# Routing most of the tokens inside the last attention block, and gathering expert outputs in expert order

**Profile.** One profiled execution on the slowest core, in us unless ns is written; L12 is line 12 of the kernel. 1 busy time (PEld: TensorE's weight loads), 2 busy tenths in 40 slices (PEclk: granted clock), 3 DMA queues, 4 the chain that ended last, 5 costly groups with the idle time before them and its releaser, 6 DMA issues.

```text
span 3805.3 us, 76891 instructions
## 1 busy us (share of the span) xinstructions
PE 3591.1 (94%) x24444; PEld 3230.7 (85%) x24444; DVE 2450.4 (64%) x4998; ACT 2170.5 (57%) x5217; POOL 1479.0 (39%) x1929
## 2 busy tenths in 40 slices
PE   7999998899999999999999999999999999968994
PEld 5777775899999899999989999998999999857993
DVE  5666674666666666666666666666666666664554
ACT  4888894555555555555555555555555555525772
POOL 4778797222222332222233222223322222226555
PEclk9999999999999999999999999999999999979997
DMA  9690000200110110011011001101110011027886
GB/s 353 261 315 1 35 1 23 79 28 28 36 41 28 68 46 28 28 36 41 28 68 41 32 28 33 44 28 68 40 33 28 28 44 33 23 91 248 283 281 199
DMA packets 99018, 302.00 MB, mean 79 GB/s; under 512 B 12080, under 2 KB 12080, under 8 KB 98096
## 3 DMA queue, kind: packets, MB, share of 16 engines
q1 hardware_dynamic: 93744, 283.29, 21.9%
q0 software_dynamic: 5120, 16.78, 1.3%
HBM read 233.45 MB, written 100.66 MB: 88 GB/s over the span
## 4 chain that ended last, share of the span: by engine, by line
PE 86%; issue 4%; DVE 4%; POOL 3%; ACT 1%; DMA 1%; DVEq 0%; SPq 0%; POOLq 0%; ACTq 0%
PE ps L1011 59%; PE ps L1348 9%; PE ps L1131 2%; PE ps L1112 2%; PE ps L1091 2%; PE ps L1132 2%; PE ps L1126 1%; PE ps L1155 1%; PE ps L1450 1%; DVE arena_r L2014 1%; POOL xs_d L988 1%; PE ps L1465 1%; PE ps L1269 1%; ACT arena_r L1640 1%; DVE arena_f L2062 1%
## 5 line engine op out<-in xcount | busy, mean ns | idle before, releaser
L1011 PE MATMUL ps<-arena_r 128*128 128x256 f32 (+3 forms) x17364 | 2696.5, 308 | 42.0 <-DVE arena_r L2014 15.4
L1011 PEld LDWEIGHTS ps<-arena_r 128*128 128x128 f32 (+1 forms) x17364 | 2360.2, 188 | 198.2 <-DVE arena_r L2014 23.3
L1640 ACT ACTIVATE arena_r<-ps 128x512 fp32r<-128x512 f32 (+6 forms) x1608 | 738.2, 476 | 697.1 <-PE ps L1348 377.4
L2014 DVE TENSOR_TENSOR arena_r<-ps,arena_r 128x512 fp32r<-128x512 f32 (+4 forms) x1532 | 792.1, 530 | 508.5 <-ACT arena_r L1640 497.3
L2062 DVE CUSTOM_DVE_ANT_0 arena_f<-ps,arena_f 128x801 f32<-128x801 f32 (+1 forms) x512 | 523.3, 1022 | 259.9 <-PE ps L1011 237.6
L793 POOL CAST arena_r<-arena_f 128x512 fp32r<-128x512 f32 x196 | 121.1, 618 | 1124.8 <-PE ps L1011 965.8
L1348 PE MATMUL ps<-arena_f 128*128 128x128 f32 (+1 forms) x3328 | 505.5, 274 | 39.7 <-DVE arena_r L2014 21.2
L1774 ACT ACTIVATE arena_f<-arena_f 128x1601 f32<-128x1601 f32 x256 | 418.0, 1633 | 129.5 <-DVE arena_f L2066 129.2
L1348 PEld LDWEIGHTS ps<-arena_f 128*128 128x128 f32 (+1 forms) x3328 | 378.7, 140 | 59.4 <-DVE arena_r L2014 31.4
L1640 ACT ACTIVATE arena_r<-arena_f 128x512 fp32r<-128x512 f32 (+1 forms) x749 | 386.4, 538 | 68.5 <-DVE arena_f L2499 35.1
L2088 DVE TENSOR_REDUCE arena_f<-ps 128x1 f32<-128x800 f32 (+1 forms) x256 | 252.1, 990 | 156.7 <-PE ps L1091 153.7
(11 more groups left out here) (176 smaller groups left out, 3113.5 us busy)
## 6 DMA issues: line engine op xcount, KB each, us to landing
xs_d<-arena_f SPq DMA_DIRECT2D x33, 1024.0 KB, 13.9
arena_f<-in_wq SPq DMA_DIRECT2D x66, 512.0 KB, 3.6
arena_f<-in_wo SPq DMA_DIRECT2D x64, 512.0 KB, 3.5
spare<-in_ctx_t SPq DMA_DIRECT2D x32, 800.5 KB, 8.3
arena_f<-in_wg SPq DMA_DIRECT2D x32, 512.0 KB, 4.8
arena_f<-in_wu SPq DMA_DIRECT2D x32, 512.0 KB, 5.7
arena_f<-in_wd SPq DMA_DIRECT2D x32, 512.0 KB, 3.7
arena_f<-xs_d SPq DMA_DIRECT2D x31, 512.0 KB, 4.0
```

The source lines that it names most:

```text
L1011: ins = pe.matmul(dst, left[a], right[c], start=start and n == 0, stop=stop and n == len(parts) - 1)
L1640: return act.activation(dst, src, ACT.Copy, **kw)
L2014: return dve.tensor_tensor(dst, src, raw(hi), ALU.subtract)
```

**Timings so far.**

| what | value |
|---|---|
| median of three runs | 3805.03 us (3804.58 to 3807.69) |
| the profiled execution's own time | 3807.0 us |
| its span in the profile | 3805.3 us |
| PE busy over the span | 3591.1 us (94%) |
| DVE, ACT, POOL busy over the span | 64%, 57%, 39% |
| PE busy in the last attention block, 3262 to 3350 us | 83.33 of 88 us |
| PE busy, 3400 to 3420 us | 5.73 of 20 us, granted clock 0.69 |
| PE busy, 3520 to 3680 us (expert loop) | 160 of 160 us, granted clock 1.00 |
| PE busy, 3760 us to the end | 0 |

**Reference program.**

```python
x = x + L0_xattn(layernorm(x), ctx)
x = x + L0_ffn(layernorm(x))
x = x + L1_xattn(layernorm(x), ctx, mask)      # 32 heads, 8 key/value heads, 1601 keys
h = layernorm(x).reshape(-1, 512)              # 1024 tokens
scores = sigmoid(h @ gate_w.T) + bias          # 16 experts
w, idx = top_k(scores, 4)
w = w / (sum(w) + 1e-20)
for each expert e and the tokens t that chose it:
    out[t] += w[t, e] * ((silu(h[t] @ Wg[e].T) * (h[t] @ Wu[e].T)) @ Wd[e].T)
out += (silu(h @ Sg.T) * (h @ Su.T)) @ Sd.T    # the shared expert
x = x + out
```

**Change tried.** Rows of batches 0 to 2 (`EARLY`, six row tiles of eight) are loaded, normalised, transposed, given their logits, choices and slots, and scattered while the last block of the last batch runs; their transposes, logits and counts take turns in the ring of PSUM banks. The shared expert's gate and up weights are loaded and split there too. The last batch's two row tiles are taken from SBUF after the block, without the reload; their part of the routing stands between the shared expert's products. A token's four choices are now found with the vector engine's max and max-index instructions and then put in expert order, so that the gathers of choice k, for all eight row tiles, wait for a smaller number of stored tiles the smaller k is; the ring for gathered rows has 16 places in place of 8. The buffers are laid out anew to suit.

```diff
 CAP = TOK // QT
 TILES = (TOK * P * TOPK + E1 * (QT * P - 1)) // (QT * P)
 SPARE_TILE = E1 * CAP
-RING1 = 8
+RING1 = 16
+ROW_GROUPS = TOPK - 1 + 5
+EARLY = TOK - QT
 FILLS = 4
-WK = TOPK
...
 
+        ROWS_IN = {t: 3 + t for t in range(EARLY)}
+        ROWS_NORMED = {t: t // 2 for t in range(EARLY)}
+        ROWS_X = {t: 2 + t for t in range(EARLY)}
+        ROOT_READY, LOGITS_AT, CHOICE_AT, PLACES_AT = 9, 9, 11, 14
+        ROUTE = {"X": ROWS_X, "L": {0: LOGITS_AT}, "N": {0: PLACES_AT}}
+        SHARED_HIGHS = {10: 0, 11: 1, 12: 2, 13: 3}
...
-            run(KVH - 1, plan, more, more)
+            run(KVH - 1, plan if more else Plan(ROUTE), more, more)
 
...
+        def tiles_of_experts(n):
+
+            return (TOK * P * TOPK + n * (QT * P - 1)) // (QT * P)
+
+        def row_group(k, t):
+
+            if k < TOPK - 1:
+                return k, TOK
+            return TOPK - 1 + (t // 2 if t < 6 else t - 3), 2 if t < 6 else 1
...
+            def scatter(t):
+
+                for k in range(TOPK):
+                    pool.indirect_dma_start(
+                        out=xs_d.rearrange("r q p c -> (r q p) c"),
+                        out_offset=bass.IndirectOffsetOnAxis(ap=slot_i[:, t, k:k + 1].bitcast(U32), axis=0),
+                        in_=xrow(t), in_offset=None).then_inc(dma_sc[t // EARLY], 16)
...
                     pool.wait_ge(pe_kv, blk * TT + (TT + KV0))
+                    if last_block:
+                        for t in range(EARLY):
+                            row_splits(t)
+                        split_o(1, 0, ld + 64, m + 2, [0])
+                        gu_lows(0, range(4))
+                        pool.wait_ge(dve_slot, 1)
+                        for t in range(SCATTERS_FIRST):
+                            scatter(t)
+                        split_o(1, 0, ld + 64, m + 2, [1])
+                        for t in range(SCATTERS_FIRST, EARLY):
+                            scatter(t)
+                        root_of_rows(EARLY, TOK, m + 5)
+                        number(tile_num, [[1, TILES]], 0, 0)
+                        return
...
+            pool.wait_ge(dve_slot, 2)
+            for t in range(EARLY, TOK):
+                scatter(t)
...
             ys_rows = ys_d.rearrange("r q p c -> (r q p) c")
-            for i in range(2):
-                pool.wait_ge(dma_ys[i], CTX0 + 16 * ((TILES + 1 - i) // 2))
-            for t in range(TOK):
-                for k in range(TOPK):
-                    n = TOPK * t + k
+            for k in range(TOPK):
+                for i in range(2):
+                    pool.wait_ge(dma_ys[i], CTX0 + 16 * ((tiles_of_experts(E1 - TOPK + k + 1) + 1 - i) // 2))
+                for t in range(TOK):
+                    n = TOK * k + t
                     if n >= RING1:
                         pool.wait_ge(dve_sum, WK + n - RING1 + 1)
                     pool.indirect_dma_start(
-                        out=xrow[:, n % RING1, :], out_offset=None, in_=ys_rows,
+                        out=gathered[:, n % RING1, :], out_offset=None, in_=ys_rows,
                         in_offset=bass.IndirectOffsetOnAxis(ap=slot_i[:, t, k:k + 1].bitcast(U32), axis=0),
-                    ).then_inc(dma_row[n % RING1], 16)
+                    ).then_inc(dma_row[row_group(k, t)[0]], 16)
...
+                def route(s, ring_free):
+
+                    for t in placed(ROWS_X, s):
+                        ring_free(("X", t))
+                        x_transposes(t, plan.bank(("X", t)))
+                    if s == LOGITS_AT:
+                        ring_free(("L", 0))
+                        gate_logits(range(EARLY), plan.bank(("L", 0)))
+                    if s == PLACES_AT:
+                        ring_free(("N", 0))
+                        positions(0, EARLY, plan.bank(("N", 0)))
+
+                units(u0_, plan, b, g, next_block if more else None, None if more or g < KVH - 1 else route)
+
+            def x_transposes(t, bank):
+
+                pe.wait_ge(dve_xnat, t + 1)
+                for k in range(KT):
+                    ins = pe.transpose(ps[:, bank, k * P:(k + 1) * P], xrow(t)[:, k * P:(k + 1) * P], ident)
+                ins.then_inc(pe_mx, 1)
+
+            def gate_logits(tiles, bank):
+
+                pe.wait_ge(dma_gate, WDKV0 + 32)
+                for n, t in enumerate(tiles):
+                    pe.wait_ge(act_xg, t + 1)
+                    for k in range(KT):
+                        ins = pe.matmul(ps[:, bank, n * E1:(n + 1) * E1], xnT_g[t][:, k, :], gate_sb[:, k, :],
+                                        start=(k == 0), stop=(k == KT - 1))
+                ins.then_inc(pe_lg, 1)
+
+            def positions(first, end, bank):
+
+                pe.wait_ge(dve_sel, 1 if first == 0 else 2)
+                pe.wait_ge(pool_num, 4)
+                n = (end - first) * E1
+                for i, left in enumerate((tri128, ones)):
+                    ins = pe.matmul(ps[:, bank, i * P:i * P + n], left,
+                                    sel[:, first:end, :].rearrange("p t e -> p (t e)"), start=True, stop=True)
+                ins.then_inc(pe_lg, 1)
...
             shared_up(0)
+            for t in range(EARLY, TOK):
+                x_transposes(t, T[t - EARLY])
+            gate_logits(range(EARLY, TOK), Y)
             shared_up(1)
-            positions()
+            positions(EARLY, TOK, U)
             shared_up(2)
             shared_up(3)
             pe.wait_ge(dve_wl, 2)
...
+                def route(s):
+
+                    for t in placed(ROWS_X, s - 1):
+                        rows_exact(t, plan.bank(("X", t)))
+                    if s == LOGITS_AT + 1:
+                        gate_exps(0, EARLY, plan.bank(("L", 0)))
+                    if s in SHARED_HIGHS:
+                        gu_highs(0, [SHARED_HIGHS[s]])
+
+                units(b * UNITS + g * GRP, plan, b, g, next_block if more else None, route if last_block else None)
+
+            def rows_exact(t, bank):
+
+                act.wait_ge(pe_mx, t + 1)
+                copy(xnT_g[t], ps[:, bank, :].rearrange("p (k s) -> p k s", s=P)).then_inc(act_xg, 1)
...
+                def route(s):
+
+                    for t in placed(ROWS_NORMED, s):
+                        row_normed(t)
+                    if s == CHOICE_AT:
+                        choices(0, EARLY)
+                    if s == PLACES_AT + 1:
+                        places(0, EARLY, plan.bank(("N", 0)))
+
+                units(u0_, plan, b, g, next_block if more else None, route if last_block else None)
...
+            def choices(first, end):
+
+                n = end - first
+                part = slice(first, end)
+                dve.wait_ge(act_lg, 1 if first == 0 else 2)
+                if first == 0:
+                    dve.wait_ge(dma_gate, WDKV0 + 32)
+                    dve.wait_ge(pool_num, 4)
+                link(B, dve.tensor_scalar(sc[:, part, :], sc[:, part, :], 1.0, None, ALU.add))
+                link(B, dve.reciprocal(sc[:, part, :], sc[:, part, :]))
+                link(B, dve.tensor_tensor(sc[:, part, :], sc[:, part, :], strided(bias_sb, 0, (0, n), (1, E1)),
+                                          ALU.add))
+                for t in range(first, end):
+                    ins = dve.max(out=best[:, t, :], in_=sc[:, t, :])
+                link(B, ins)
+                for t in range(first, end):
+                    ins = dve.max_index(out=best_i[:, t, :].bitcast(U32), in_max=best[:, t, :], in_values=sc[:, t, :])
+                link(B, ins)
+                link(B, dve.tensor_scalar(e_of_k[:, part, :], best_i[:, part, 0:TOPK].bitcast(U32), -1.0, float(E1),
+                                          ALU.mult, ALU.add))
+                link(B, dve.tensor_tensor(picked[:, part], strided(e_down, 0, (0, n), (0, TOPK), (1, E1)),
+                                          strided(e_of_k, first, (TOPK, n), (1, TOPK), (0, E1)), ALU.is_equal))
+                dve.tensor_reduce(sel[:, part, :], strided(picked, first, (TOPK * E1, n), (1, E1),
+                                                           (E1, TOPK)), AX_X, ALU.add).then_inc(dve_sel, 1)
+                link(B, dve.tensor_reduce(wsum[:, part], best[:, part, 0:TOPK], AX_X, ALU.add))
+                link(B, dve.tensor_scalar(wsum[:, part], wsum[:, part], 1e-20, None, ALU.add))
+                link(B, dve.reciprocal(wsum[:, part], wsum[:, part]))
+                dve.wait_ge(dve_sel, 1 if first == 0 else 2)
+                link(B, dve.tensor_tensor(pick_k[:, part, 0, :], sel[:, part, :], strided(e_down, 0, (0, n), (1, E1)),
+                                          ALU.mult))
+                for t in range(first, end):
+                    ins = dve.max(out=by_expert[:, t, :], in_=pick_k[:, t, 0, :])
+                link(B, ins)
+                link(B, dve.tensor_tensor(picked[:, part], strided(e_down, 0, (0, n), (0, TOPK), (1, E1)),
```

(184 more changed lines are left out.)

253 lines of the change are left out of this document (113 added, 140 removed).

**Outcome.** New time over old: 0.9879, so faster.

The time fell from 3805.18 to 3758.77 us (medians of four runs each), a ratio of 0.9879 with a 95% interval of 0.9861 to 0.9896. The profiled execution took 3759.3 us with a span of 3757.6 us, 47.7 us less than the 3805.3 us before.

What follows compares the result with a forecast made beforehand. Between attention and expert loop a chain, not TensorE, was taken to bound the kernel. Earlier loop start 52, less 10 for the longer block, plus 18 at the end gave 60 us: 3805 to 3745 us, range 3728 to 3766.

Steps and rivals of the forecast that it cites:

- The earlier start of the expert loop: Between attention and expert loop: about 50 us of TensorE work and waits remain of 104 us, so about 52 us earlier.
- GpSimd's part: Behind the attention: slots near 27 us, 8 scatters at 1.3 us and 2.7 us of landing end near 42 us.
- the waits: TensorE behind the attention: 5 to 7 us of waits for copies, choices and DVE.
- The shared products: TensorE behind the attention: shared products of 13.6 us and 24.1 us still to do.
- the transposes, logits and positions: TensorE's work on the two row tiles left behind the attention: about 7 us.
- The longer last block: Last attention block: six row tiles' transposes, logits, positions and some 30 small DVE operations cost 10 us.
- the stalls: Last attention block: the rest of the 10 us charged, beyond about 6 us of TensorE.
- The end: Final gathers: the first 16 start in GpSimd's 18.41 us idle time, saving about 18 us; gathers stay GpSimd's chain.
- The feared slower outcome: Last block and end: serialised routing adds 62 us, early gathers gain nothing, 3815 us; chance 0.02 slower by over 0.2%.

**Why the prediction was right in direction and 14 us too high in size.**

The forecast was a gain of 60 us: 52 from an earlier start of the expert loop, less 10 for a longer last attention block, and 18 at the end. Measured were 46.4 us in the medians and 47.7 us in the profiled spans. The spans split into 52.2, less 22.0, 16.9, and 0.6 inside the expert loop. One term, the block, is 12 us off, and that is nearly the whole miss.

**What made the kernel faster.** Two moves account for 31 to 34 of the 47.7 us by which the profiled span fell. GpSimd's 24 scatters of row tiles 0 to 5 left the path between the attention and the expert loop: issued behind the last two tiles' slots again, the kernel's span was 17.1 us longer, 14.4 of it behind the attention. And the gathers begin before the last tile is stored: with every gather waiting for the last store, the span was 16.9 us longer, and the end behind TensorE's last product was back at the 54.5 us of the kernel before. The other 14 to 16 us (a remainder; no run has it alone) are what the norm, transposes, logits and choices of six row tiles gain behind the attention, net of the longer block.

**The earlier start of the expert loop: right, by luck in its parts.** Forecast: 52 us, from 50 us of work and waits behind the attention, with GpSimd's part fitting beside TensorE's. Measured: 51.4 us behind the attention in place of 103.6, so 52.2. But the waits were put at 5 to 7 us and were 10.7, of which 9.8 was one wait: GpSimd, which works in order, computed the inverse root for the last two row tiles only when the 24 early scatters were out, 11.3 us after their variance was ready. With the root moved ahead of eight of those scatters the kernel took 3747.13 us, and its span was 13.2 us shorter. The shared products, forecast at 37.7 us, took 35.1, and the transposes, logits and positions, forecast at 7 us, took 5.7; these two hid the miss.

**The longer last block: the step that failed.** "I charge 10 us: about 6 us of TensorE, the rest stalls." It was 22 us, and no row stood behind the 4 us for the stalls. The trace of the kernel after splits the 21.6 us from the first transposes of the block's heads to the start of its last outputs (69.6 us, 48.0 before) in three. The logits stand in it so:

```profile
3328.70 3.75 PE L1621 MATMUL ps<-spare,spare 128*128 128x16 f32 x32 [0.28 <-DVE arena_r L2144]
3332.29 2.19 PE L1621 MATMUL ps<-spare,arena_f 128*128 128x16 f32 x16
3334.32 1.63 PE L1094 MATMUL ps<-arena_r 128*128 128x256 f32 x6
```

- Six row tiles transposed through the shared ring of PSUM banks: 7.2 us (25.6 us to the first logit product; the same attention work took 18.4 before), of which 2.4 us are the transposes and most of the rest waits, the longest 1.61 us, for the DVE's low parts.
- The 24 logit products: 5.6 us. With one column chunk of four they took 1.4 us and the block shrank by 4.7 us.
- From there to the end 8.8 us: the positions (0.4 us), 5.8 us of waits for the DVE where the kernel before had 0.6, and the attention's own products at the lower clock. From 3334.32 to 3342.02 us these took 7.1 us without their wait; the same products behind the short logits, at a clock of 1.00, took 4.5. So by estimate about 2.6 us are the clock's.

So products were undercounted a little (8.4 us, not 6), and stalls and clock, allowed 4 us, took about 13. Cutting the DVE's 8 us of choices and 4 us of places into pieces did not bring it back: with the pieces the block took 72.2 us. The 7.2 us of the transposes and their waits are read from the trace alone; no run took them out.

**The clock inside the block was not in the sum at all.** Windows of the kernel after:

```profile
3330.00:3332.00 2.00, 2.00 (x20) 2.00 (x19) 0.00 (x0) 0.00 (x0) 0.00 (x0) 1.00 0.00 0
3332.00:3334.00 2.00, 2.00 (x19) 2.00 (x19) 0.00 (x0) 0.00 (x0) 0.00 (x0) 0.95 0.00 0
3334.00:3336.00 2.00, 1.95 (x9) 1.66 (x8) 0.19 (x1) 1.48 (x4) 0.00 (x0) 0.50 0.00 0
...
3340.00:3342.00 2.00, 2.00 (x15) 1.87 (x14) 1.83 (x9) 0.31 (x1) 0.00 (x0) 0.84 0.00 0
```

Shortly before the end of the run of 16-column logit products (3328.70 to 3334.32 us) the granted clock went from 1.00 (2.4 GHz) to 0.50 (1.2 GHz), and six attention products that take 0.95 us took 1.63. The same code does not always pay the same. In the trace of the kernel whose gathers wait for the last store, the logits began at 3326.41 us and the clock fell some 2 us into them:

```profile
3328.00:3330.00 2.00, 2.00 (x14) 2.00 (x13) 0.00 (x0) 0.00 (x0) 0.00 (x0) 0.61 0.00 0
```

There the logits took 8.4 us in place of 5.6, and the block 72.5 us in place of 69.6. The idle stretch of 9.8 us behind the attention also brought the clock to 0.50, from 3386 us: the eight transposes behind it took 1.97 us, against 1.04 without the stretch. The Trainium skill, "TensorE: Matmul & The Clock Gate", Part 1, says that the clock follows how busy the array has lately been. The idle stretch agrees. In the logits there was no idle stretch: the rows show the engine busy 2.00 of 2.00 us, and the clock fell all the same. The measurement decides here.

**The end: right.** Forecast 18 us from starting 16 gathers in GpSimd's idle time, GpSimd staying the chain; measured 16.9. The gathers were issued one in about 1.3 us throughout, and the expert loop lost nothing to them (276 of 276 us busy, with or without).

**The feared slower outcome** (62 us of serialised routing in the block, no gain at the end) came in part, 22 us of longer block, and was far from enough to outweigh the gains.

**What to carry to other kernels.**

Work moved from an empty stretch into a full one is paid there, in the waits of every ring it joins, not only in its own instructions: here 8.4 us of TensorE's work made the block 22 us longer, and the move was still worth it because most of what left the path, the scatters, was on an engine that had been nearly idle in the block. When an engine that works in order gets a long queue of cheap issues, look for the one small result that the path needs and put it ahead of them: 0.9 us of root behind the scatters cost 13.2 us. A gather that waits only for the stores it can need starts before the last store at no cost to the loop that it overlaps.

**What the runs showed of the hardware that was not expected.**

Small operations of the DVE on SBUF took several times as long beside GpSimd's splits. Timelines of the kernel after, the DVE's copy and GpSimd's operations:

```profile
3351.51 1.05 DVE L2496 COPY spare<-spare 128x16 f32<-128x16 f32 x1
...
3349.99 2.55 POOL L969 TENSOR_TENSOR arena_r<-spare,arena_r 128x512 fp32r<-128x512 f32 x2
```

The copy ends at 3352.56 us and GpSimd's subtraction at 3352.54; with the choices cut in pieces, GpSimd was done earlier and the same copy took 0.17 us. The Trainium skill, "SBUF — State Buffer", section "SBUF: two separate sides", says that the DVE and GpSimd share a pair of ports under a lock held for a whole instruction, that copies and operations of one tensor and a scalar can need it, and those with two SBUF inputs too when GpSimd reads SBUF; the rows agree. In the kernel with the choices in pieces, an operation of 128x6 and a scalar and one of two 128x96 inputs also took 1.00 and 1.06 us beside GpSimd's subtractions, while a reciprocal of 128x6 between them took 0.19 us.

Also, the clock fell during a run of 16-column products in which TensorE never paused. With these cut to 1.4 us it fell later, from 3341 us, when TensorE had run dry for 3.53 us. In the kernel before, where such products and transposes followed each other, TensorE was busy 16 of 16 us from 3372 to 3388 us at a clock of 0.50 throughout; the clock rose between 3392 and 3396 us (0.75 in the mean), under 512-column products.
